# A graph-attention kernel whose logit stages weigh each group of edges two groups behind its addition

## What was changed

On VectorE `weigh` runs two groups behind `add`, where it ran one behind. On ScalarE `sum_up` runs four groups behind the one-hot matrix, where it ran three behind, and on GpSimd the logits of a group are written five gathers behind, where they were written four behind. The prologues and epilogues of the three loops are changed to match. The ring keeps six slots, and no instruction of the arithmetic is added or taken away.

```diff
-LAG = 5
+LAG = 6
...
                 distance(n, k, it)
                 step(n - AHEAD, (k - AHEAD) % R, it - (1 if k < AHEAD else 0))
                 onehot(n, k)
-                sum_up(n - AHEAD - 1, (k - AHEAD - 1) % R)
-            for n in range(AHEAD + 1):
+                sum_up(n - AHEAD - 2, (k - AHEAD - 2) % R)
+            for n in range(AHEAD + 2):
                 distance(n, n, 0)
-                if n == AHEAD:
-                    step(0, 0, 0)
+                if n >= AHEAD:
+                    step(n - AHEAD, n - AHEAD, 0)
                 onehot(n, n)
-            ring_loop(act, R, AHEAD + 1, ahead_and_back)
+            ring_loop(act, R, AHEAD + 2, ahead_and_back)
             for n in range(NG - AHEAD, NG):
                 step(n, n % R, n // R)
-                sum_up(n - 1, (n - 1) % R)
-            sum_up(NG - 1, (NG - 1) % R)
+                sum_up(n - 2, (n - 2) % R)
+            for n in range(NG - 2, NG):
+                sum_up(n, n % R)
...
                 add(n, k, it)
-                weigh(n - 1, (k - 1) % R)
-            add(0, 0, 0)
-            ring_loop(dve, R, 1, step)
-            weigh(NG - 1, (NG - 1) % R)
+                weigh(n - 2, (k - 2) % R)
+            for n in range(2):
+                add(n, n, 0)
+            ring_loop(dve, R, 2, step)
+            for n in range(NG - 2, NG):
+                weigh(n, n % R)
```

## What the kernel has to compute

```python
def gatv2_layer(x, Ws, bs, Wd, bd, attn, src, dst):
    hs = (x @ Ws + bs).reshape(N, H, HD)
    hd = (x @ Wd + bd).reshape(N, H, HD)
    hs_e = hs[src]
    e = jax.nn.leaky_relu(hs_e + hd[dst], SLOPE)
    logits = jnp.einsum('ehd,hd->eh', e, attn)
    ...
```

## Where the time went without the edit

| what | value |
|---|---|
| median of three runs | 2728.53 us (2725.99 to 2729.68) |
| the profiled execution's own time | 2726.92 us |
| its span in the profile | 2725.2 us |
| TensorE busy over the span | 2400.5 us (88%) |
| VectorE busy | 1839.9 us (68%) |
| ScalarE busy | 1221.4 us (45%) |
| GpSimd busy | 1131.8 us (42%) |
| `lg_tt<-lg_ps,lg_hse` addition on VectorE, x184 | 175.7 us, 955 ns each |
| `lg_tt<-lg_tt,lg_arow` multiply and reduce on VectorE, x2208 | 408.9 us |
| products with the one-hot matrix on TensorE, x2208 | 439.5 us |

### One profiled run, no edit

The page is one execution under the profiler, slowest core; times in us unless marked ns, Lnnn a source line. Parts: engine busy times, 40 slices in busy tenths (PEclk is TensorE's granted clock), DMA queues, the critical chain, the costliest instruction groups (busy, mean ns, idle before and its releaser), DMA issues. The chain is left out here.

```text
span 2725.2 us, 50550 instructions
## 1 busy us (share of the span) xinstructions
PE 2400.5 (88%) x8992; PEld 1378.8 (51%) x8993; DVE 1839.9 (68%) x7143; ACT 1221.4 (45%) x4147; POOL 1131.8 (42%) x1505
## 2 busy tenths in 40 slices
PE   4997999929997997999929995998599999999995
PEld 2554555515554664555515553887245455554542
DVE  4886999968997976999968997758232232223221
ACT  1005999928885215999928886630000000000000
POOL 0104666627774104666627774210233333333330
PEclk9998999969998998999969998898799999999997
DMA  4005888818896005888838985212672565255223
GB/s 156 22 24 192 267 263 266 261 54 308 305 304 221 24 24 193 266 264 264 265 126 305 306 302 174 65 63 59 183 187 48 129 143 126 46 130 138 48 46 80
DMA packets 143642, 452.86 MB, mean 166 GB/s; under 512 B 23921, under 2 KB 50834, under 8 KB 143486
## 3 DMA queue, kind: packets, MB, share of 16 engines
q0 software_dynamic: 74816, 328.91, 38.7%
q1 hardware_dynamic: 68754, 123.14, 16.0%
HBM read 417.66 MB, written 38.30 MB: 167 GB/s over the span
## 5 line engine op out<-in xcount | busy, mean ns | idle before, releaser
L949 POOL DMA_INDIRECT lg_hse<-hs_table,src_columns x368 | 353.7, 961 | 327.3 <-POOLq L806 123.3
L1047 PE MATMUL lg_ps<-hd_parts,lg_ohT 128*128 x2208 | 439.5, 329 | 49.5 <-ACT lg_ohT L1095 27.0
L1147 DVE CUSTOM_DVE_ANT_0 lg_tt<-lg_tt,lg_arow 128x96 f32<-128x96 f32 x2208 | 408.9, 247 | 0.0
L2647 ACT ACTIVATE h<-h 128x512 f32<-128x512 f32 x46 | 28.9, 629 | 754.0 <-DVE h L2685 754.0
L1047 PEld LDWEIGHTS lg_ps<-hd_parts,lg_ohT 128*128 128x128 bf16 x2208 | 208.5, 97 | 308.6 <-issue 189.9
L1051 PE MATMUL lg_ps<-lg_hse,ident 128*128 128x388 f32 x736 | 300.5, 490 | 0.0
L2580 PE MATMUL routed_psG<-expert_weights,h 128*128 x552 | 251.2, 605 | 33.6 <-issue 17.3
L1312 PE MATMUL ag_ps<-expert_weights 128*128 128x388 f32 x736 | 243.0, 494 | 12.0 <-ACT expert_weights L1327 12.0
L1312 PE MATMUL ag_ps<-ag_msg,ag_oh 128*128 128x388 f32 x736 | 242.4, 493 | 11.8 <-ACT ag_msg L1327 11.8
L2616 PE MATMUL routed_psY<-expert_weights,h 128*128 x736 | 246.4, 488 | 2.5 <-DVE h L2699 2.5
L2580 PE MATMUL routed_psU<-expert_weights,h 128*128 x552 | 244.5, 592 | 0.0
(11 more groups left out here) (420 smaller groups left out, 3850.9 us busy)
## 6 DMA issues: line engine op xcount, KB each, us to landing
lg_dstrow<-sorted_dst SPq DMA_DIRECT2D x184, 128.0 KB, 4.9
expert_weights<-in_L_ffn_Wu_dram SPq DMA_DIRECT2D x36, 384.0 KB, 7.4
expert_weights<-in_L_ffn_Wg_dram SPq DMA_DIRECT2D x36, 384.0 KB, 13.7
expert_weights<-in_L_ffn_Wd_dram SPq DMA_DIRECT2D x9, 1536.0 KB, 22.4
lg_hse<-hs_table,src_columns POOLq DMA_INDIRECT x368, 5.2
xn_table<-expert_weights SPq DMA_DIRECT2D x11, 384.0 KB, 4.0
hs_table<-proj_row SPq DMA_DIRECT2D x10, 388.0 KB, 2.3
hs_table<-mid_row SPq DMA_DIRECT2D x10, 388.0 KB, 2.4
```

Of the source, the lines that this page charges most:

```text
L949: self.pool.indirect_dma_start(self.hse[:, k, j, :], None, self.K.hs_tab, bass.IndirectOffsetOnAxis(ap=self.K.srccol[:, 2 * n + j:2 * n + ...
L1047: last = pe.matmul(ps[q][j][:, a, 0:HW], ohT[:, k % ONEHOT_SLOTS, j * P:(j + 1) * P], K.hdp[:, bass.ds(b, 1), part_, a * HW:(a + 1) * HW], ...
L1147: last = dve.tensor_tensor_reduce(out=t4[:, x // HH, cols], in0=t4[:, x // HH, cols], in1=arow[:, x // HH % 2, cols], scale=1.0, scalar=0. ...
L2647: act.activation(su[:, k, :], su[:, k, :], ACT.Silu).then_inc(silu_made, 1)
```

## Measured

Run time stayed within half a per cent, up by 0.17%.

The changed kernel takes 2733.01 us (median of 14 runs, 2728.22 to 2735.95) against 2728.45 us of before (14 runs, 2725.44 to 2730.14). The ratio is 1.0017 with a 95% interval of 1.0009 to 1.0025, so it is slower by 4.6 us, by little but measurably.

What follows compares the result with a forecast made beforehand. VectorE was taken as the limit in the logit stages, at 3.50 us per group as before; 2728.5 us plus 2 x 2.4 = 4.8 us of start gaps gave 2733.3 us, stated as 2733.0, range 2726 to 2739.

Steps and rivals of the forecast that it cites:

- idle time of VectorE at the start of each logit stage: Before the third addition in each logit stage, VectorE idles 2.4 us that weighing filled before; two stages cost 4.8 us.
- VectorE is the limit and has nothing to give in the steady state: In the logit stages VectorE is busy for all 20.00 us of each window; 3.50 us per group stays as before.
- The looser wait for the absolute values: In each weighing on VectorE, the loosened wait gives nothing back in the steady state, since VectorE does not idle there.
- The size of the gap: At the stage start VectorE idles from 238.56 to 240.96, 2.4 us, until TensorE's third group allows the third addition.
- the gap adds up to the end: Behind the start gap VectorE runs without a gap with the same work left, so two stages cost 4.8 us.
- The end of the stage: At the end of each logit stage, the last weighing is followed by the same sum and logit as before.
- A small gain from ScalarE: At the stage start, ScalarE without its first sum may bring TensorE on earlier, costing a shade less than 4.8 us.
- The strongest way to the other side: Short ScalarE waits hidden in VectorE's pipelined spans, some 0.05 us in 184 groups: 9 us freed against 5 lost, about 2724 us.

## Looking back

### Why the prediction was right

**The main cause is idle time of VectorE at the start of each logit stage.** The change puts a third addition ahead of the first weighing. That addition needs the third group's products from TensorE, and VectorE sits idle for 2.40 us in the first stage and 2.39 us in the second, 4.8 us in all; the medians moved by 4.6 us (2728.45 to 2733.01 us), with an interval of 2.5 to 6.8 us. VectorE has no idle time later in the stage with which to make it up. With VectorE's old order put back, and ScalarE's sums and GpSimd's logits left one group later, the kernel took 2727.31 us beside 2727.73 us of before.

**That VectorE is the limit and has nothing to give in the steady state** held. Before as after, VectorE is busy for 20.00 of 20.00 us in the middle of the stage, and additions follow each other after 3.50 and 3.49 us. The looser wait for the absolute values brought nothing, since that wait was never where time went. Even three groups of lag leave the 3.49 us.

**The size of the gap** was right: the third addition was expected at 240.96 us after an idle time of 2.4 us, and came at 241.09 after 2.40. It was read from the rows of before, as the second group's delay of 1.43 us from TensorE's first product to the addition, laid on the third group's products at 239.53; they began at 239.67.

**That the gap adds up to the end** held too. With the third addition put first but the old order from the fourth on, VectorE idled 2.31 us and the stretch from the second addition to the last weighing was 320.4 us, against 318.0 us with the old order from the start and no gap. That kernel took 2730.63 us. With two gaps, of 2.31 and 2.40 us, in a kernel that weighs three groups behind, the stretch was 323.1 us and the time 2736.33 us, where 2737.8 us had been expected. The end of the stage was as the prediction had it: 2.8 us from the last weighing to the last logits, before and after.

**A small gain from ScalarE**, which has no sum ahead of its first groups any more, was allowed for but not seen: TensorE began the third group 3.3 us after the second both before (236.25 to 239.53) and after (236.40 to 239.67), with no idle time between.

**The strongest way to the other side**, short waits of VectorE hidden inside its pipelined rows in each of 184 groups and worth 9 us in all, did not show. Without VectorE's idle time, the stretch from the second addition of a stage to its last weighing was 318.49 and 318.44 us before and 318.18 and 318.16 us after: 0.6 us less in both stages together. VectorE's old order, with the later sums, reached 318.0 and 318.1 us, so even this little is not a gain of the new order. With thirteen groups in the old order and 78 in the new one the kernel took 2728.01 us, no gain over the 2727.73 us of before. That run also shows when the same reordering is cheaper: made at the fourteenth group, where TensorE has had time to run ahead, it left gaps of 0.58 us in the first stage and 0.43 and 0.51 us in the second.

The exact agreement of the predicted 2733.0 with the measured 2733.01 us is luck, and so in part is the agreement within 0.2 us of the difference, since its interval runs from 2.5 to 6.8 us and nearly the same gap with the old order behind it cost 2.9 us. Single runs of the changed kernel spread from 2728.2 to 2736.0 us, and of the 6.1 us between the two traces only 3.4 us lie within the logit stages: the two gaps of 2.40 and 2.39 us, less the 0.67 us that the late gather cost the kernel before, and less small differences in the first waits and in the steady state.

### What to carry to other kernels

Deepening the lag between two steps of the engine that sets the pace removes no work from it; it only moves one piece of its work from the start of the stage to the end, and at the start its supplier has no lead over it yet. So read two things before such a change: whether the pacing engine waits for the later step at all in the steady state, and when the one more input that the prologue asks for will be there. If a longer lag is wanted for another reason, make the shift some groups into the loop, once the supplier has run ahead; here that left about half of the price within the stage.

### What had not been expected

TensorE needs 3.27 us a group at its own pace and VectorE 3.49 us, so TensorE gains 0.22 us a group. By that alone a gap of 2.4 us would be closed only after about eleven groups (2.4 / 0.22), and TensorE is also held back by late gathers. In the trace of before one gather held it for 2.07 us, of which 0.67 us reached VectorE; in the kernel that shifts after thirteen groups, a wait of 0.71 us for a gather in the second stage came with the second, unforeseen gap of 0.51 us. The lead of TensorE over VectorE is thus what absorbs gathers that land late.

The lead is limited, though. In the second stage of before, the time from TensorE's first product of a group to the group's addition grows from 1.41 us in the second group to 3.33 us in the eleventh and then stops growing. In the three kernels that start in VectorE's old order it stays under 3.7 us throughout. A back-to-back addition needs more: TensorE's next group starts about 3.5 us after this one and takes 1.4 us to its addition, while VectorE is ready 0.88 us after the addition before. By this estimate some 0.3 us (3.5 + 1.4 - 3.7 - 0.88) of the gap stay however late the shift is made. No run made it later than the fourteenth group.

Late gathers occur in every order. TensorE's waits for them come to 7.8 to 11.5 us a stage, in 17 to 26 waits, in the traces of all six kernels; the largest single wait is the one of 2.07 us before, and with one trace of each kernel nothing can be said of how often such a one comes.
